# Four activation banks, one shared bank for side work and a deeper lag in a transformer-block kernel on one core

**Profiler page.** One profiled execution on the slowest core, in us unless ns is written; L12 is line 12 of the kernel. 1 busy time (PEld: TensorE's weight loads), 2 busy tenths in 40 slices (PEclk: granted clock), 3 DMA queues, 4 the chain that ended last, 5 costly groups with the idle time before them and its releaser, 6 DMA issues.

```text
span 693.5 us, 10307 instructions
## 1 busy us (share of the span) xinstructions
PE 667.6 (96%) x2913; PEld 456.6 (66%) x2913; DVE 503.4 (73%) x1676; ACT 446.6 (64%) x1186; POOL 322.1 (46%) x307
## 2 busy tenths in 40 slices
PE   8999989899999899999989999999999999999997
PEld 4677767676666656666656576666766667777664
DVE  3777797659577887859696958687686866676563
ACT  5666635566557667766767666777667774666663
POOL 3767651554544435353626343544335352635242
PEclk9999999999999999999999999999999999999999
DMA  6743205648483829091837457483919391939390
GB/s 203 181 100 104 47 17 121 138 96 163 95 164 86 173 52 206 25 215 22 185 75 168 91 127 147 90 169 79 195 28 214 73 212 29 209 89 214 88 213 16
DMA packets 54112, 85.24 MB, mean 123 GB/s; under 512 B 6692, under 2 KB 15528, under 8 KB 53928
## 3 DMA queue, kind: packets, MB, share of 16 engines
q1 hardware_dynamic: 54056, 84.60, 56.5%
HBM read 76.18 MB, written 4.19 MB: 116 GB/s over the span
## 4 chain that ended last, share of the span: by engine, by line
PE 79%; DVE 13%; issue 3%; ACT 3%; POOL 2%; POOLq 0%; DVEq 0%
PE bank L1005 18%; PE bank L1021 9%; PE bank L1023 9%; PE bank L1022 9%; PE bank L919 6%; PE bank L1002 4%; PE bank L996 4%; PE bank L946 4%; PE bank L997 3%; PE bank L937 3%; DVE hid L783 3%; PE bank L970 2%; DVE u L807 2%; PE bank L1048 1%; PE bank L981 1%
## 5 line engine op out<-in xcount | busy, mean ns | idle before, releaser
L577 POOL TENSOR_TENSOR hid_lo<-hid,hid_hi 128x512 fp32r<-128x512 f32 x112 | 144.0, 1286 | 294.3 <-ACT hid_hi L653 294.3
L643 ACT ACTIVATE bank<-bank,b 128x512 f32<-128x512 f32 x256 | 167.0, 652 | 74.2 <-PE bank L1023 72.1
L783 DVE TENSOR_TENSOR hid<-bank,spread 128x512 f32<-128x512 f32 x256 | 174.4, 682 | 46.3 <-PE bank L1002 27.9
L1005 PE MATMUL bank<-hid,w 128*128 128x512 f32 x366 | 186.7, 592 | 0.0
L1021 PE MATMUL bank<-xh,w1l 128*128 128x512 f32 x320 | 178.3, 557 | 0.8 <-DVE hid L783 0.8
L807 DVE SCALAR_TENSOR_TENSOR u<-st,aexp,bank 128x2 f32<-128x2 f32 x512 | 108.1, 211 | 76.8 <-ACT st L659 74.2
L659 ACT ACTIVATE st<-u 128x2 f32<-128x2 f32 x512 | 103.7, 203 | 92.6 <-DVE u L807 92.4
L1022 PE MATMUL bank<-xl,w1h 128*128 128x512 f32 x320 | 126.5, 395 | 0.0
L1023 PE MATMUL bank<-xh,w1h 128*128 128x512 f32 x320 | 126.2, 394 | 0.0
L1021 PEld LDWEIGHTS bank<-xh,w1l 128*128 128x128 f32 x320 | 60.5, 189 | 37.8 <-issue 21.5
L653 ACT CAST hid_hi<-hid 128x512 fp32r<-128x512 f32 x137 | 83.4, 609 | 1.0 <-DVE hid L783 0.9
(11 more groups left out here) (104 smaller groups left out, 868.3 us busy)
## 6 DMA issues: line engine op xcount, KB each, us to landing
spread<-gates SPq DMA_DIRECT2D x256, 256.0 KB, 9.3
turned<-raw SPq DMA_DIRECT2D x32, 128.0 KB, 2.3
w<-W SPq DMA_DIRECT2D x10, 256.0 KB, 3.0
res<-X SPq DMA_DIRECT2D x8, 256.0 KB, 4.2
gates<-gateT SPq DMA_DIRECT2D x16, 128.0 KB, 2.2
gateT<-gates SPq DMA_DIRECT2D x16, 128.0 KB, 6.2
out<-res SPq DMA_DIRECT2D x8, 256.0 KB, 9.8
rope<-ropes SPq DMA_DIRECT2D x1, 1024.0 KB, 7.4
```

The costliest lines, as they stand in the source:

```text
L577: nc.gpsimd.tensor_tensor(hid_lo[:, n % NPB], hid[:, n % NSB], hid_hi[:, n % NPB].bitcast(F32), ALU.subtract).then_inc(lo_pool, 1)
L643: nc.scalar.activation(act_out, hid_ps[n % NHP][:], ACT.Silu, bias=b1[:, j:j + 1]).then_inc(silu_ready, 1)
L783: nc.vector.tensor_tensor(hid[:, n % NSB], hid_ps[n % NHP][:], spread[:, r // GC % NGB, r % GC], ALU.mult).then_inc(gated_ready, 1)
L1005: nc.tensor.matmul(y[:], w2[:, cols], hid[:, n % NSB], start=(j == 0), stop=(j == NH - 1)).then_inc(used, 1)
```

**Starting point.**

| | before |
|---|---|
| median of 3 runs | 695.37 us (695.27 to 695.42) |
| profiled execution, its own time | 695.32 us |
| its span in the profile | 693.5 us |
| TensorE matmul busy (PE) | 667.6 us, 96% |
| VectorE busy (DVE) | 503.4 us, 73% |
| ScalarE busy (ACT) | 446.6 us, 64% |
| GpSimd busy (POOL) | 322.1 us, 46% |
| mean granted TensorE clock | 0.997 of full speed |
| chain that ended last, by engine | PE 79%, DVE 13%, issue 3%, ACT 3%, POOL 2% |
| casts to `hid_hi` (one for each split piece) | 137, 609 ns each |
| subtractions to `hid_lo` on GpSimd | 112, 1286 ns each |

**Reference program.**

```python
def reference(...):
    x = x + attn_a(layernorm(x))   # softmax attention with xpos rotation, decay table D
    x = x + ffn(layernorm(x))      # 64 experts, top 8, plus 2 shared experts
    x = x + attn_b(layernorm(x))   # state scan, 512 positions
    x = x + ffn(layernorm(x))      # the same weights as before
...
# ffn, xf is tokens x 128:
    probs = softmax(xf @ router_w + router_b)
    tw, ti = top_k(probs, 8)
    tw = tw / sum(tw)
    routed = sum over e of (weight of e in tw) * (silu(xf @ W1[e] + B1[e]) @ W2[e] + B2[e])
    shared = sum over 2 of silu(xf @ sW1 + sB1) @ sW2 + sB2      # hidden width 256 each
...
# attn_b: one state of width 32 for each batch, position after position
    state = tanh(state * exp(A) + bu_t)
    y = states @ C_w.T + C_b + x @ D_w.T + D_b
```

**Change tried.**

- The first product turns over four PSUM banks (0, 1, 2 and 6) and no longer three, and all side work of the jobs shares bank 5.
- The second product follows the first by six slots and no longer by four; `hid` has seven buffers for five, `hid_hi` and `hid_lo` six for four.
- Which pieces are split, and on which engine the cast and the subtraction are made, is listed by kind of job. Of 320 pieces, 149 are split where it was 137: the jobs without scan steps go from 12 splits to 13 (the first), 14 (the second) and 15 (the last three); the eleven with scan steps stay at 7. Some casts move from ScalarE to GpSimd (18) and VectorE (4).
- Side tasks move by a few slots, and the steps of the scan start one slot later. The statistics of the layer norm ahead of the scan move one slot earlier.
- The end of the last job is done in halves of 256 columns, with two stores.
- At the start, the first normalisation of attention is shared between ScalarE and VectorE, and the matmuls that keep TensorE running while it waits are three and a half, not four.

```diff
 NR = NE * HE // P
 NH = NS + NR
 STATE = 32
-GATE_LAG, HI_LAG, LO_LAG, LAG = 1, 2, 3, 4
+GATE_LAG, HI_LAG, LO_LAG, LAG = 1, 2, 3, 6
 
 NSB = LAG + 1
-NPB = 4
-NHP = 3
+NPB = 6
+NHP = 4
...
+LAST = len(JOBS) - 1
+LEFT, RIGHT = slice(0, 256), slice(256, 512)
+HIDDEN_LAST = 0
...
     "stats": -28, "aggregate": -27, "rstd": -32, "nmean": -19, "apply": -13, "transpose": 1, "x_turned": -4,
     "q": 4, "k": 5, "values": 11, "copy_q": 3, "copy_k": 5, "copy_values": 11, "rotate_q": 7, "rotate_k": 8,
-    "turn_q": 1, "add_q": 5, "turn_k": 1, "add_k": 9, "split": 18, "split_low": 30, "score": (35, 35, 40, 43),
+    "turn_q": 1, "add_q": 5, "turn_k": 1, "add_k": 9, "split": 18, "split_low": 38, "score": (35, 35, 40, 43),
...
-IDLE_FIRST = 4
+IDLE_FIRST = 3
...
-    SCAN.append(max(end(0, 2 * _i + 1) + 15, SCAN[-1] + SCAN_SLOTS if SCAN else 0))
...
 BUSY = [any(steps_at(s) for s in range(NH * q, NH * (q + 1))) for q in range(len(JOBS))]
-LO_POOL = [(1, 5, 7, 10, 12, 15, 17) for _ in JOBS]
-LO_DVE = [() if busy else (0, 2, 3, 9, 14) for busy in BUSY]
+KIND = ["busy" if BUSY[q] else ("first" if q == 0 else "last" if q == len(JOBS) - 1 else "early" if q < 3 else "late")
+        for q in range(len(JOBS))]
+LO_POOL_BY = {
+    "first": (1, 7, 11, 12, 14, 15, 17), "early": (3, 5, 11, 12, 13, 16, 17, 19),
+    "busy": (1, 5, 9, 10, 12, 15, 18), "late": (2, 5, 9, 10, 12, 15, 16),
+    "last": (0, 3, 4, 7, 8, 9, 10, 12, 16, 18),
+}
+LO_DVE_BY = {
+    "first": (3, 4, 5, 9, 13, 16), "early": (0, 1, 4, 9, 14, 15), "busy": (),
+    "late": (0, 3, 4, 7, 13, 14, 17, 18), "last": (1, 2, 11, 14, 15),
+}
+HI_DVE_BY = {"first": (), "early": (13,), "busy": (), "late": (16,), "last": (4,)}
+HI_POOL_BY = {"first": (15,), "early": (16,), "busy": (1,), "late": (13, 18), "last": (15,)}
+LO_POOL, LO_DVE, HI_DVE, HI_POOL = [[by[kind] for kind in KIND] for by in (LO_POOL_BY, LO_DVE_BY, HI_DVE_BY, HI_POOL_BY)]
 SPLIT = [tuple(sorted(a + b)) for a, b in zip(LO_POOL, LO_DVE)]
+HI_ACT = [tuple(j for j in s if j not in a + b) for s, a, b in zip(SPLIT, HI_DVE, HI_POOL)]
...
 PREPARE = {
-    "stats": -21, "aggregate": -20, "normalise": -20, "transpose": -14, "turned": -14, "high": -12,
-    "logits": -12, "low": -11, "maxima": -11, "replace": -10, "below_max": -10, "tanh": -9,
-    "reciprocal": -8, "choose": -7, "scale": -5, "gateT": -3, "gate_copy": -3, "gate_parts": 3,
+    "stats": -19, "aggregate": -18, "normalise": -18, "transpose": -14, "turned": -14, "high": -12,
+    "logits": -12, "low": -11, "maxima": -11, "replace": -10, "below_max": -10, "tanh": -9, "reciprocal": -8,
+    "choose": -7, "scale": -5, "gateT": -3, "gate_copy": -3, "gate_parts": 5,
 }
...
+    "stats": -56, "aggregate": -55, "normalise": -67, "transpose": -39, "turned": -37, "logits": -34,
+    "high": -37, "low": -10, "maxima": -38, "replace": -36, "below_max": -35, "tanh": -32, "reciprocal": -26,
+    "choose": -17, "scale": -17, "gateT": -9, "gate_copy": -16,
...
-SCAN_IN = {"stats": 8, "aggregate": 9, "normalise": 11, "transpose": 12, "bu": 14}
-SCAN_OUT = {"direct": 0, "product": 1, "add": 2}
+SCAN_IN = {"stats": 7, "aggregate": 9, "normalise": 11, "transpose": 12, "bu": 15}
+SCAN_OUT = {"direct": 0, "product": 1, "add": 1}
...
+
 TAKEN = set()
 for _c in range(NC):
-    for _task, _first, _last in (("prepare1", "logits", "maxima"), ("prepare2", "logits", "maxima"), ("scan_in", "bu", "bu")):
+    for _task in ("prepare1", "prepare2"):
+        for _first, _last in (("transpose", "turned"), ("logits", "maxima"), ("gateT", "gate_copy")):
+            TAKEN.update(range(slot(_task, _first, _c), slot(_task, _last, _c) + 1))
+    for _task, _first, _last in (("finish1", "transpose", "add"), ("finish2", "transpose", "add"),
+                                 ("scan_in", "transpose", "transpose"), ("scan_in", "bu", "bu")):
         TAKEN.update(range(slot(_task, _first, _c), slot(_task, _last, _c) + 1))
...
         ("finish1", "transpose"), ("finish2", "transpose"), ("prepare1", "transpose"), ("prepare2", "transpose"),
-        ("prepare1", "gateT"), ("prepare2", "gateT"), ("scan_in", "transpose")),
-    6: (("attend", "transpose"), ("attend", "values"),
-        ("prepare1", "logits"), ("prepare2", "logits"), ("scan_out", "direct"), ("scan_in", "bu")),
+        ("prepare1", "logits"), ("prepare2", "logits"), ("prepare1", "gateT"), ("prepare2", "gateT"),
+        ("scan_out", "direct"), ("scan_in", "transpose"), ("scan_in", "bu")),
+    6: (("attend", "transpose"), ("attend", "values")),
...
-S0, S1 = 5, 6
+SB, XV = 5, 6
+HIDDEN = (0, 1, 2, XV)
...
-        hid_ps, y_ps, bu = ps[0:3], ps[3:5], ps[7]
+        hid_ps, y_ps, bu = [ps[bank] for bank in HIDDEN], ps[3:5], ps[7]
...
+        hi_act, hi_dve, hi_pool = sem("hi_act"), sem("hi_dve"), sem("hi_pool")
...
+        def wait_high(eng, q, j):
+            if j in HI_DVE[q]:
+                eng.wait_ge(hi_dve, nth(HI_DVE, q, j))
+            elif j in HI_POOL[q]:
+                eng.wait_ge(hi_pool, nth(HI_POOL, q, j))
+            else:
+                eng.wait_ge(hi_act, nth(HI_ACT, q, j))
...
+                if job(1, c) == LAST:
+                    for half in range(2):
+                        if half == 0:
+                            sp.wait_ge(emptied[SB], fills(SB, "finish2", "transpose", c) + 1)
+                        else:
+                            sp.wait_ge(right_added, 1)
+                        batches = slice(half * G // 2, (half + 1) * G // 2)
+                        sp.dma_start(dst[:, batches], block_of(c)[:, batches]).then_inc(stored, 16)
+                    return
...
+            def high_or_low(s):
                 for q, j in behind(s, HI_LAG):
+                    if j in HI_POOL[q]:
+                        n = q * NH + j
+                        if n >= NPB:
+                            pool.wait_ge(used, n - NPB + 1)
+                        wait_hidden(pool, q, j)
+                        nc.gpsimd.tensor_scalar(hid_hi[:, n % NPB], hid[:, n % NSB], 1.0, 0.0, ALU.mult, ALU.add).then_inc(hi_pool, 1)
                     if j in LO_POOL[q]:
                         n = q * NH + j
-                        pool.wait_ge(hi_ready, nth(SPLIT, q, j))
+                        wait_high(pool, q, j)
                         nc.gpsimd.tensor_tensor(hid_lo[:, n % NPB], hid[:, n % NSB], hid_hi[:, n % NPB].bitcast(F32),
                                                 ALU.subtract).then_inc(lo_pool, 1)
...
-                    for k in range(TI):
+                    for k in range(TI if b else TI // 2):
                         last = nc.scalar.activation(xna[:, k], res[:, k, b], ACT.Identity, bias=nmean[:, b % 2, k:k + 1],
                                                     scale=rstd[ln(2, b)][:, k:k + 1])
...
-                    if j in SPLIT[q]:
+                    if j in HI_ACT[q]:
                         n = q * NH + j
                         if n >= NPB:
                             act.wait_ge(used, n - NPB + 1)
                         wait_hidden(act, q, j)
-                        nc.scalar.copy(hid_hi[:, n % NPB], hid[:, n % NSB]).then_inc(hi_ready, 1)
+                        nc.scalar.copy(hid_hi[:, n % NPB], hid[:, n % NSB]).then_inc(hi_act, 1)
...
-                        nc.scalar.activation(yT[:], y_ps[q % 2][:], ACT.Identity, bias=sb2sum[:]).then_inc(yT_ready, 1)
+                        if q == LAST:
+                            for cols in (LEFT, RIGHT):
+                                nc.scalar.activation(yT[:, cols], y_ps[q % 2][:, cols], ACT.Identity, bias=sb2sum[:]).then_inc(yT_ready, 1)
+                        else:
+                            nc.scalar.activation(yT[:], y_ps[q % 2][:], ACT.Identity, bias=sb2sum[:]).then_inc(yT_ready, 1)
...
+                    if b == 0:
+                        for k in range(TI // 2, TI):
+                            last = nc.vector.tensor_scalar(xna[:, k], res[:, k, b], mv[ln(2, b)][:, k, 0:1], rstd[ln(2, b)][:, k:k + 1],
+                                                           ALU.subtract, ALU.mult)
+                        last.then_inc(xna_first, 1)
...
-            def low_part(s):
+            def high_or_low(s):
+                for q, j in behind(s, HI_LAG):
+                    if j in HI_DVE[q]:
+                        n = q * NH + j
+                        if n >= NPB:
+                            dve.wait_ge(used, n - NPB + 1)
+                        wait_hidden(dve, q, j)
+                        nc.vector.tensor_scalar(hid_hi[:, n % NPB], hid[:, n % NSB], 1.0, 0.0, ALU.mult, ALU.add).then_inc(hi_dve, 1)
+                        return True
                 for q, j in behind(s, LO_LAG):
                     if j in LO_DVE[q]:
                         n = q * NH + j
-                        dve.wait_ge(hi_ready, nth(SPLIT, q, j))
+                        wait_high(dve, q, j)
                         nc.vector.tensor_tensor(hid_lo[:, n % NPB], hid[:, n % NSB], hid_hi[:, n % NPB].bitcast(F32),
```

(71 more changed lines are left out.)

82 lines of the change are left out of this document (38 added, 44 removed).

**Forecast.** The prediction took TensorE to bound the kernel, busy 667.6 of 693.5 us. Its terms, 1.9 + 4.0 + 2.5 + 0.6 + 0.4 - 2.4 = 7.0 us gained, gave 688.4 us, range 683.5 to 694.5.

**After the run.** Run time went up by 0.63%.

| | before | after |
|---|---|---|
| median, 20 runs of each | 696.10 us (693.36 to 698.92) | 701.47 us (695.57 to 705.02) |
| ratio after to before | | 1.0063 [1.0038, 1.0087] |
| profiled execution, its own time | 695.32 us | 698.78 us |
| its span | 693.5 us | 697.0 us |
| PE busy | 667.6 us | 665.5 us |

The change made the kernel slower by 0.6%. The ratio leaves out executions that lie far above the fastest of the same kernel. The profiled execution after is one of the quicker ones of its kernel, 2.7 us under the median.

The account below looks back on a forecast made before the run.

Parts of the forecast that it names:

- Twelve more split pieces: TensorE's own work in the jobs: a split slot takes 1.40 us against 1.56 us unsplit, so twelve more save 1.9 us.
- The waits for GpSimd's low parts: TensorE's 4.5 us of waits in five places: two more slots between products and six buffers take off 4.0 us.
- The waits for the rows ahead of the scan: TensorE's 9.5 us in seven places: statistics begin one slot earlier, normalisation and transposes keep their slots; 2.5 us off.
- The end in halves: Eviction, transposes and addition, 2.12 us in a row: each step's second half hides behind the next, saving 0.6 us.
- 0.4 us at the start: At the kernel's start, a gain of 0.4 us, counted beside the end's 0.6 us.
- The single side bank: Between one job's last transposes and another's logits, TensorE waits for VectorE or ScalarE to empty it; 2.4 us charged.
- the strongest way to the other side: Each of 16 jobs stalls about 0.7 us at two side tasks, 22 us, ending near 708 us; chance of slower 0.13.

**Why the prediction was wrong.**

The forecast was a gain of 7 us, 688.4 us with a range from 683.5 to 694.5 us. The changed kernel took 701.47 us, 0.63% more than the kernel before (ratio 1.0063, 95% interval 1.0038 to 1.0087).

**The main cause.** In the jobs with scan steps, the changed table gives the low part of piece 9, no longer that of piece 7, to GpSimd. This 1.27 us subtraction then runs beside VectorE's normalisation of the rows ahead of the scan and holds up a pair of its instructions, up to 1.60 us for 0.60 us; six of the eight normalisations became longer. TensorE was already waiting at that place in seven of the eight, so the delay goes straight into its queue: its waits there grew from 9.5 to 14.6 us, with single ones of up to 2.7 us where the longest had been 1.6 us. Behind some of the longest waits the granted clock fell to 0.50. With piece 7 put back alone the changed kernel took 691.04 us, ratio 0.9919 to the kernel before, with waits of 9.5 us. With piece 9 put into the kernel before alone, that kernel took 707.10 us, ratio 1.0150, with waits of 14.4 us. The swap of one piece is worth some 10 us either way.

**How 10 us came out of 5 us of waits.** The product of span and (1 - mean clock) is an estimate of the time that a low clock costs an execution. Its median is 9.1 us in the changed kernel and 2.8 us with piece 7 put back. That makes 6.3 us for the clock beside 5.1 us of waits, 11.4 us in all, where the medians differ by 10.4 us. In the kernel before, the product has a median of 3.5 us in 17 runs and of 1.4 us in 17 others, so against that kernel the clock costs 5.6 to 7.7 us, no less than the whole loss of 5.4 us. A slot took 2.34 us at half clock and 1.56 us at full clock. In all profiles, each stretch at half clock ahead of the end stands behind one of TensorE's waits of 1.9 us or more.

This fits the Trainium skill, TensorE: Matmul & The Clock Gate, section What's actually happening, by which the share of pulses that the clock gate lets through is set by how busy TensorE has been lately. The wait alone does not decide it here: a wait of 2.66 us was followed by a clock of 0.50 at one place and of 1.00 at another in one execution.

**The second cause.** The low parts of the weights were moved to a later slot of attention. GpSimd's queue then ran without a gap until 99.46 us, and VectorE's subtraction of the router's maxima, 0.41 us long elsewhere, lasted 5.04 us, from 94.71 to 99.75; before the change it lasted 3.72 us. TensorE's wait grew from 2.9 to 4.3 us. With that one slot put back alone the subtraction took 2.59 us, the wait 1.8 us, the first job started 4.3 us earlier, and the kernel took 697.19 us, ratio 1.0012 (0.9992 to 1.0033).

**The steps of the prediction, one by one.**

- *Twelve more split pieces save 0.16 us each, 1.9 us.* Right where it can be read alone: the job before the last, in which three more second products are split ones, took 31.83 us where it was 32.34 us, 0.17 us a piece. The job ahead of that one, with the same 12 split second products between its first matmul and the next job's, took 32.72 us, 0.38 us more than before; why stays open.
- *The waits for GpSimd's low parts fall by 4.0 us of 4.5.* Right for these matmuls, which waited 0.1 us in all. But 3.1 us of the 4.5 were one wait in the first job, and that job now has a wait of 1.8 us for rows that GpSimd normalises, which the forecast did not name. That leaves 2.6 us.
- *The waits for the rows ahead of the scan fall by 2.5 us, since their statistics start one slot earlier.* This is the step that failed, in sign. They grew by 5.1 us. Even without the collision, with piece 7 put back, they stayed at 9.5 us, so no gain of the earlier statistics shows (no run moved the statistics alone). The normalisation did not wait for them: in that kernel GpSimd had the last of its inputs ready at 238.4 us, and VectorE, busy without a gap from 234.0 us, came to the normalisation at 240.0 us. Moving one piece of its work ahead of another does not bring the last one forward. The step also looked only at which slots the tasks of that chain kept, not at what the other engines were given in the same slots.
- *The end in halves saves 0.6 us.* Right: from the eviction to the end of the span it took 4.2 us, before 4.9 us.
- *0.4 us at the start.* Right at the start itself: the first projection of attention began at 9.40 us, before 9.77 us. By the first job it was lost: that job started 4.4 us later, by the second cause and by new waits of 0.9 and 1.2 us at the side bank.
- *The single side bank costs 2.4 us.* Near: the waits that can be laid to it are 1.2, 0.9 and 1.1 us, 3.2 us in all (no run gave the side work its second bank back, so this is argued). That each job would stall twice at this bank, named as the strongest way to the other side, did not come.
- *What was left out.* The clock had no term at all, though the profile before shows a stretch at half clock behind its wait of 2.95 us. And the fourth bank had no gain of its own: with three banks the changed kernel took 705.81 us, 4.3 us more, with 2.8 us of waits for `hid`.

With piece 7 and the earlier slot for the weights both put back, the kernel took 686.49 us, ratio 0.9869 (0.9841 to 0.9897), and no stretch ahead of the end was at half clock. So the change without these two numbers gains 10.2 us, and the two took it away and more: 10 us by the piece and 4 to 5 us by the weights. That 10.2 us stands near the 7.0 us of the forecast is in part luck: its 2.5 us for the earlier statistics gave nothing, and the clock and the fourth bank, which gave something, were not in it. How the 10.2 us divide among them was not measured.

**What to carry to other kernels.**

When a change moves work between slots or engines, look at what GpSimd and VectorE do at the same moment, not only at each chain by itself: an instruction that takes more time than its twins beside a GpSimd instruction is the sign, and it matters most where TensorE already waits. Keep TensorE's single waits short: eight waits that together became 5.1 us longer cost some 10 us here, once themselves and once in clock. When a large change gives less than its parts, put back single numbers of its tables before doubting its structure.

**What the runs showed of the hardware.**

VectorE's normalisation, with one f32 input from SBUF, stood still while GpSimd's subtraction of 1.27 us ran: its pair took 1.0 us more and ended 0.34 us after that subtraction. This agrees with the Trainium skill, SBUF — State Buffer, section Who interferes with whom, by which a pair of ports that VectorE shares with GpSimd goes to one of the two for a whole instruction and the other is blocked, where VectorE works in a mode with two ports, as `tensor_scalar` can. No trace here shows the mode.

The hold can outlast one instruction. One VectorE subtraction, with both inputs in SBUF and 0.41 us long elsewhere, took 3.72, 5.04 and 2.59 us in three kernels (before, changed, and changed with the weights' low parts put back), and ended 0.28, 0.29 and 0.28 us after the last instruction of GpSimd's unbroken row: VectorE did not get in between GpSimd's instructions.

The clock makes a kernel's time wide. The changed kernel ran in 695.6 to 705.0 us, and the one with both numbers put back, with clocks of 0.996 to 1.000, in 685.2 to 688.7 us. The waits for `xns` in two profiles of the changed kernel are the same 14.6 us, while the mean clock is 0.992 in one and 0.983 in the other. Ahead of the end of all eight profiled executions, the shortest wait of TensorE with half clock behind it was 1.92 us and the longest without was 3.08 us; the same wait of 2.66 us at one place was followed by half clock in one execution and not in the other.
